# A gated recurrence on eight cores: the first chunk of x in two transfers, and first products of 256 columns

## The chip, the cores and the metric

The kernel runs on the eight cores of one Trainium2 chip, as two dies of four cores. Each core takes 16 of the 128 sequences and works alone; no data passes between cores. The metric is the device time of one execution in microseconds, that of the slowest core. A core has five engines that run their own instruction streams and wait for each other by semaphores: TensorE (PE; its weight loads are listed as PEld), VectorE (DVE), ScalarE (ACT), GpSimd (POOL) and SyncE (SP), which here only issues transfers. TensorE's clock has two levels, 1.2 and 2.4 GHz, and starts at the lower.

## The reference

Three projections of x by matrices of 512 x 512, two gates by sigmoid, a normalised pair of gates, and a recurrence along time:

```python
forget_gate = jax.nn.sigmoid(jnp.einsum('bsd,hd->bsh', input_seq, W_f) + b_f)
input_gate = jax.nn.sigmoid(jnp.einsum('bsd,hd->bsh', input_seq, W_i) + b_i)
gate_sum = forget_gate + input_gate + EPS
forget_norm = forget_gate / gate_sum
input_norm = input_gate / gate_sum
candidate = jnp.einsum('bsd,hd->bsh', input_seq, W_h) + b_h
new_info = input_norm * candidate
log_cumprod = jnp.cumsum(jnp.log(forget_norm + EPS), axis=1)
...
hidden = jnp.cumsum(scaling * new_info, axis=1)
hidden = hidden + jnp.exp(log_cumprod) * initial_hidden[:, None, :]
x = x + hidden
```

x is 128 sequences of 128 steps by 512 features, float32.

## The kernel before

A core's 16 sequences form four groups of four (512 tokens, TOK). The 512 features of x are four chunks of 128 (KC, the contraction), the 512 hidden features four blocks (HC). A unit is one group and one hidden block, so there are 16 units; each has a tile of 128 x 512 in PSUM for FORGET, INPUT and CAND: 48 tiles. `order` lists them: first both gates of all units, then all candidates.

To keep float32 accuracy, x and W are each split in a high part (rounded to float32r by a cast) and a low part (the rest, by a subtraction). A chunk of a tile takes three products: high W x high x, high W x low x, low W x high x. A tile is 4 chunks x 3 = 12 products, each 512 columns wide, each with its own weight load.

The start of the program is what the change touches. SyncE issues the first loads in one queue: x's chunk 0 of group 0 (`x_tile`, 258 KB), the first half of W's chunk 0 (`raw[0][:, FIRST_W]`, 128 KB, enough for the two gates of unit 0), its second half, W's chunk for the other pair of hidden blocks (`load_w(KC)`), then x and W of chunks 1, 2 and 3 by turns. In the trace W lands in a tile named weight. VectorE casts x's chunk 0 (L457) and subtracts (L466); ScalarE casts W's first half chunk (L348), its second half and the other W chunks (L367) and x's chunks 1 to 3 (L344); VectorE makes the low parts of W (L490, L497) and x (L466).

TensorE first runs warm-ups, products into a bank not yet in use: two of constant ones, six of a constant called ripple, and after x's chunk 0 has landed two more (L711). Then `first_gates` does chunk 0 of the eight tiles of units 0 to 3 (24 products: for unit 0, then the rest of its pair, then the other pair), then chunks 1 to 3 of the first four tiles (`first_part`, L716). From there `project` takes the tiles in order (L755 to L757). ScalarE applies the sigmoids as tiles get ready, VectorE does the recurrence as scans.

The waits that govern chunk 0 and the first products of chunk 1: `first_x_high` and `first_w_high` (both casts), `x_low_ready`, `first_w_low`, then `w_high_ready` counted in the order in which W's chunks come. ScalarE's and VectorE's streams are written out by hand in the same order.

Of the kernel before, what the change touches and what calls it, by code (L numbers as in the profile page):

```python
# [38 lines left out]
WARM_UPS = 6  # L39
# [17 lines left out]
def build(nc, x, x_rows, w_gates, w_cand, bias_in, cond_in, out):  # L57
    ctx = ExitStack()
    with ctx:  # L59
# [37 lines left out]
        first_x_loaded = [sem(f"first_x_loaded{c}") for c in range(KC)]  # L97
# [20 lines left out]
        first_x_high = sem("first_x_high")  # L118
        x_high_ready = sem("x_high_ready")
# [85 lines left out]

        def late(n):
# [18 lines left out]
        def _(sp):  # L225
# [115 lines left out]
        def _(act):  # L341
            def split_high(c):
                act.wait_ge(first_x_loaded[c], 16)
                nc.scalar.copy(steps(x_high[:, 0, c, :]), behind_pads(x_tile[:, c, :])).then_inc(x_high_ready, 1)  # L344

# [50 lines left out]
            def bias_candidate(k, j):  # L396
                u = 2 * k + j
                act.wait_ge(logits_ready, place[u, CAND] + 1)
                if k < 2:

                    act.wait_ge(x_low_ready, KC)
# [13 lines left out]
            first_weights_high()  # L415
            for c in range(KC):
# [37 lines left out]
        def _(dve):  # L454
            def first_high():
                dve.wait_ge(first_x_loaded[0], 16)
                nc.vector.tensor_copy(  # L457
                    steps(x_high[:, 0, 0, :]), behind_pads(x_tile[:, 0, :])
                ).then_inc(first_x_high, 1)

            def first_low(c):
# [9 lines left out]
            def second_high():  # L471
                dve.wait_ge(second_x_loaded[1], 16)

                dve.wait_ge(x_high_ready, KC)
# [4 lines left out]
            def second_low(i):  # L479
                dve.wait_ge(x_high_ready, KC + i)  # L480
# [155 lines left out]
            first_high()  # L636
            for c in range(KC):
                first_low(c)
                if c == 0:
                    first_weights_low()  # L640
# [47 lines left out]
        def _(pe):  # L688
# [24 lines left out]
            def first_part(tiles, c, low_w, low_x):  # L713
                for u, kind in tiles:
# [3 lines left out]
                        start=c == 0 and not (low_w or low_x), stop=c == KC - 1 and low_w,  # L718
                    )
                    if c == KC - 1 and low_w:  # L720
                        done.then_inc(logits_ready, 1)

            def first_gates():
# [5 lines left out]
                first_part(unit, 0, low_w=False, low_x=False)  # L729
                pe.wait_ge(x_low_ready, 1)  # L730
# [98 lines left out]
```

## Time and profile before

| | |
|---|---|
| runs shown | 145.53, 146.33, 165.05 us (median 146.33) |
| profiled execution, time | 144.52 us |
| profiled execution, span of the slowest core (core 0) | 142.9 us |
| spans of the eight cores | 141.4 to 142.9 us |
| TensorE busy, core 0 | 135.7 us, 95% |
| VectorE busy, core 0 | 118.2 us, 83% |
| ScalarE busy, core 0 | 85.0 us, 59% |

The span runs from the first to the last instruction of a core; the time also has what lies around it, 1.6 us here. Ends of TensorE's products are modelled and overlap, so that the distance from one start to the next, and not the duration, tells the pace.

### The profile page before, as it was taken

To read this page: it belongs to the slowest core of one execution; us is meant where nothing else is said; L and a number is where in the kernel's file an instruction comes from. 1 tells how busy PE (TensorE), PEld (TensorE's weight loads), DVE (VectorE), ACT (ScalarE), POOL (GpSimd) and SP (SyncE) were. 2 spreads that over 40 slices of the span, in tenths; PEclk is the share of its full clock that TensorE was granted. 3 is DMA by queue.
4 is the path that set the end of the run, shared out by engine and by line. 5 is a ranking of instruction groups with operands and counts; after the bars stand their busy time and mean duration, and the time that the engine had idled before them with its cause. 6 is when DMAs were issued, how large, how long until landed. Compare 5 with 4: busy or idle time off the path is not lost.

```text
span 142.9 us, 1916 instructions; the slowest of 8 cores (141.4 to 142.9 us)
## 1 busy us (share of the span) xinstructions
PE 135.7 (95%) x586; PEld 109.7 (77%) x586; DVE 118.2 (83%) x106; ACT 85.0 (59%) x96; POOL 25.4 (18%) x40
## 2 busy tenths in 40 slices
PE   6899999999999999999999999999999999999940
PEld 2388888888888888888888888888888888888820
DVE  0555756699798898899899879879999999999991
ACT  3336579999999999969879779768513210000000
POOL 7100050015024033040040020020022212142000
PEclk9999999999999999999999999999999999999996
DMA  3999839997997999999267345345029878999731
GB/s 89 247 216 323 295 55 312 252 284 100 199 241 125 191 224 203 183 238 170 51 168 132 149 46 102 148 46 104 7 22 179 112 129 107 120 134 161 151 148 74
DMA packets 6922, 22.29 MB, mean 156 GB/s; under 512 B 1024, under 2 KB 1280, under 8 KB 6144
## 3 DMA queue, kind: packets, MB, share of 16 engines
q0 software_dynamic: 3024, 13.69, 54.7%
q1 hardware_dynamic: 3888, 8.48, 18.0%
q8 instruction: 5, 0.08, 0.2%
q14 instruction: 5, 0.04, 0.1%
HBM read 14.77 MB, written 7.40 MB: 155 GB/s over the span
## 4 chain that ended last, share of the span: by engine, by line
PE 90%; DMA 3%; DVE 2%; issue 1%; DVEq 1%; ACT 0%; SPq 0%; ACTq 0%
PE logits L757 27%; PE logits L756 27%; PE logits L755 27%; PE logits L716 10%; DMA weight<-w_gates_dram 3%; DVE retain L575 1%; DVE retain L620 1%; DVEq L59 0%; ACT wg_high L348 0%; SPq L235 0%; DVEq L617 0%; DVEq L618 0%; DVEq L552 0%; DVEq L572 0%; DVEq L573 0%
## 5 line engine op out<-in xcount | busy, mean ns | idle before, releaser
L755 PE MATMUL logits<-x_high,wg_high 128*128 128x512 f32 x108 | 42.0, 389 | 0.0
L756 PE MATMUL logits<-x_low,wg_high 128*128 128x512 f32 x108 | 42.0, 389 | 0.0
L757 PE MATMUL logits<-x_high,wg_low 128*128 128x512 f32 x108 | 42.0, 389 | 0.0
L755 PE MATMUL logits<-x_high,wc_high 128*128 128x512 f32 x64 | 24.9, 389 | 0.0
L756 PE MATMUL logits<-x_low,wc_high 128*128 128x512 f32 x64 | 24.9, 389 | 0.0
L757 PE MATMUL logits<-x_high,wc_low 128*128 128x512 f32 x64 | 24.9, 389 | 0.0
L755 PEld LDWEIGHTS logits<-x_high,wg_high 128*128 128x128 f32 x108 | 20.3, 188 | 4.2
L756 PEld LDWEIGHTS logits<-x_low,wg_high 128*128 128x128 f32 x108 | 20.3, 188 | 4.2
L757 PEld LDWEIGHTS logits<-x_high,wg_low 128*128 128x128 f32 x108 | 20.3, 188 | 4.1
L529 DVE TENSOR_TENSOR_SCAN state<-retain,start_at 128x1032 f32<-128x1032 f32 x8 | 18.5, 2307 | 2.9 <-ACT retain L392 2.9
L539 DVE TENSOR_TENSOR_SCAN total<-retain,ones_at 128x516 f32<-128x516 f32 x16 | 19.4, 1215 | 0.0
L295 POOL DMA_DIRECT2D state<-x_rows_dram x8 | 6.9, 864 | 65.8 <-DVE state L529 65.8
L755 PEld LDWEIGHTS logits<-x_high,wc_high 128*128 128x128 f32 x64 | 12.0, 188 | 2.5
L756 PEld LDWEIGHTS logits<-x_low,wc_high 128*128 128x128 f32 x64 | 12.0, 188 | 2.5
L757 PEld LDWEIGHTS logits<-x_high,wc_low 128*128 128x128 f32 x64 | 12.0, 188 | 2.5
L375 ACT ACTIVATE weight<-logits,bias 128x512 f32<-128x512 f32 x16 | 11.0, 686 | 4.8 <-PE logits L757 4.8
L516 DVE TENSOR_TENSOR forget<-forget,total 128x1024 f32<-128x1024 f32 x8 | 9.8, 1226 | 3.3 <-ACT total L384 3.2
L506 DVE TENSOR_TENSOR total<-forget,weight 128x1024 f32<-128x1024 f32 x8 | 9.7, 1209 | 3.2 <-ACT weight L375 3.2
L404 ACT ACTIVATE x_tile<-logits,bias 128x512 f32<-128x512 f32 x8 | 5.5, 686 | 11.4 <-PE logits L757 11.4
L375 ACT ACTIVATE forget<-logits,bias 128x512 f32<-128x512 f32 x16 | 10.9, 679 | 1.0 <-PE logits L716 1.0
L409 ACT ACT_TABLE_LOAD x8 | 10.3, 1283 | 1.2 <-PEq L784 1.1
L382 ACT ACTIVATE total<-total,eps 128x1024 f32<-128x1024 f32 x8 | 9.2, 1145 | 2.1 <-DVE total L506 1.9
(58 smaller groups left out, 162.3 us busy)
## 6 DMA issues: line engine op xcount, KB each, us to landing
state<-x_rows_dram POOLq DMA_DIRECT2D x8, 516.0 KB, 6.5
out_dram<-state SPq DMA_DIRECT2D x6, 516.0 KB, 5.0
x_high<-x_dram POOLq DMA_DIRECT2D x2, 1024.0 KB, 7.6
x_low<-x_dram POOLq DMA_DIRECT2D x2, 1024.0 KB, 9.7
weight<-w_gates_dram SPq DMA_DIRECT2D x7, 256.0 KB, 8.4
out_dram<-state POOLq DMA_DIRECT2D x3, 516.0 KB, 6.3
x_tile<-x_rows_dram SPq DMA_DIRECT2D x4, 258.0 KB, 6.3
state<-x_rows_dram SPq DMA_DIRECT2D x2, 516.0 KB, 8.1
```

Source lines behind the costliest of these rows:

```text
L295: pool.dma_start(state[:, k % 2, :, :], x_rows[g, :, 2 * q : 2 * q + 2, :], accum_op=ALU.add).then_inc(x_added[k], 16)
L375: nc.scalar.activation(to, bank_of(u, kind)[:, :], ACT.Sigmoid, bias=bias[:, kind, h : h + 1]).then_inc(gates_ready, 1)
L382: nc.scalar.activation(t, t, ACT.Ln, bias=eps[:, 0:1]).then_inc(log_sum_ready, 1)
L409: nc.scalar.preload_act_table_set("sigmoid_and_others")
L506: nc.vector.tensor_tensor(sums(k), flat(forget[:, k % 2, :, :]), flat(weight[:, k, :, :]), ALU.add,).then_inc(gate_sum_ready, 1)
L516: nc.vector.tensor_tensor(t, t, sums(k), ALU.mult).then_inc(forget_normed, 1)
L529: nc.vector.tensor_tensor_scan(flat(state[:, k % 2, :, :]), flat(retain[:, k % 2, :, :]), flat(start_at[:, :, :]), 0.0, ALU.mult, ALU.add, ...
L539: nc.vector.tensor_tensor_scan(total[:, k % 2, j, ::-1], retain[:, k % 2, j, ::-1], ones_at[:, j, ::-1], 1.0, ALU.mult, ALU.add,).then_inc ...
L716: done = nc.tensor.matmul(bank_of(u, kind)[:, :], low if low_w else high, (x_low if low_x else x_high)[:, 0, c, :], start=c == 0 and not ( ...
L755: nc.tensor.matmul(bank[:, :], high, xh, start=c == 0, stop=False)
L756: nc.tensor.matmul(bank[:, :], high, xl, start=False, stop=False)
L757: done = nc.tensor.matmul(bank[:, :], low, xh, start=False, stop=c == KC - 1)
```

## The change

x's chunk 0 of group 0 comes in two transfers of two sequences each (129 KB), with W's first half chunk between them. VectorE casts and subtracts the first two sequences alone; ScalarE gets a cast for the other two, behind that of W's first half chunk, and VectorE a second subtraction. TensorE's first six products (unit 0's two gates, chunk 0) become twelve of 256 columns, six on each half. Of the six ripple warm-ups ahead of x's landing four are left, and the two after it now wait for the first half only. The counts of some semaphores shift accordingly, and the halves are counted by `first_x_low` and `half_x_loaded`.

```diff
-WARM_UPS = 6
+WARM_UPS = 4
...
+        def first_rows(i):
+            return x_tile[:, 0, 2 * i * PAD : 2 * (i + 1) * PAD]
+
+        def first_half(t, i):
+            return t[:, 0, 0, 2 * i * TIME : 2 * (i + 1) * TIME]
+
+        def first_half_of(bank, i):
+            return bank[:, 2 * i * TIME : 2 * (i + 1) * TIME]
...
             for c in range(KC):
-                sp.dma_start(x_tile[:, c, :], x_rows[0, :, c, :]).then_inc(first_x_loaded[c], 16)
                 if c == 0:
+                    sp.dma_start(first_rows(0), x_rows[0, :, 0, 0 : 2 * PAD]).then_inc(half_x_loaded[0], 16)
                     sp.dma_start(raw[0][:, FIRST_W], w_source(0)[:, FIRST_W]).then_inc(first_w_loaded, 16)
+                    sp.dma_start(first_rows(1), x_rows[0, :, 0, 2 * PAD : ROW]).then_inc(half_x_loaded[1], 16)
                     sp.dma_start(raw[0][:, REST_W], w_source(0)[:, REST_W]).then_inc(w_loaded[0], 16)
                     load_w(KC)
                 else:
+                    sp.dma_start(x_tile[:, c, :], x_rows[0, :, c, :]).then_inc(first_x_loaded[c - 1], 16)
                     load_w(c)
...
+            def second_half_high():
+                act.wait_ge(half_x_loaded[1], 16)
+                nc.scalar.copy(steps(first_half(x_high, 1)), behind_pads(first_rows(1))).then_inc(x_high_ready, 1)
...
             load_sigmoid()
             first_weights_high()
+            second_half_high()
...
+            def half_low(i):
+                if i == 0:
                     dve.wait_ge(first_x_high, 1)
                 else:
-                    dve.wait_ge(x_high_ready, c)
+                    dve.wait_ge(x_high_ready, 1)
+                nc.vector.tensor_tensor(
+                    steps(first_half(x_low, i)), behind_pads(first_rows(i)),
+                    steps(first_half(x_high.bitcast(F32), i)), ALU.subtract,
+                ).then_inc(first_x_low, 1)
...
-            first_high()
+            first_half_high()
+            half_low(0)
+            first_weights_low()
+            half_low(1)
             for c in range(KC):
-                first_low(c)
-                if c == 0:
-                    first_weights_low()
+                if c >= 1:
+                    first_low(c)
                 weights_low(c)
...
+            def half_part(tiles, i, low_w, low_x):
+
+                for u, kind in tiles:
+                    high, low = weights_of(u, kind, 0)
+
+                    nc.tensor.matmul(
+                        first_half_of(bank_of(u, kind), i), low if low_w else high,
+                        first_half(x_low if low_x else x_high, i),
+                        start=i == 0 and not (low_w or low_x), stop=False, skip_group_check=True,
+                    )
...
                 pe.wait_ge(first_x_high, 1)
                 pe.wait_ge(first_w_high, 1)
-                first_part(unit, 0, low_w=False, low_x=False)
-                pe.wait_ge(x_low_ready, 1)
-                first_part(unit, 0, low_w=False, low_x=True)
+                half_part(unit, 0, low_w=False, low_x=False)
+                pe.wait_ge(first_x_low, 1)
+                half_part(unit, 0, low_w=False, low_x=True)
                 pe.wait_ge(first_w_low, 1)
-                first_part(unit, 0, low_w=True, low_x=False)
+                half_part(unit, 0, low_w=True, low_x=False)
+                pe.wait_ge(x_high_ready, 1)
+                half_part(unit, 1, low_w=False, low_x=False)
+                half_part(unit, 1, low_w=True, low_x=False)
+                pe.wait_ge(first_x_low, 2)
+                half_part(unit, 1, low_w=False, low_x=True)
...
-            pe.wait_ge(first_x_loaded[0], 16)
+            pe.wait_ge(half_x_loaded[0], 16)
             warm_up(columns, CAST_WARM_UPS)
             first_gates()
```

SyncE's first issues before (weight is where W lands, weights come from w_gates_dram):

```order
L235 DMA x_tile<-x_rows_dram 128x516
L237 DMA weight<-w_gates_dram 128x256
L238 DMA weight<-w_gates_dram 128x256
L227 DMA weight<-w_gates_dram 128x512
L235 DMA x_tile<-x_rows_dram 128x516
```

and in the changed kernel:

```order
L249 DMA x_tile<-x_rows_dram 128x258
L250 DMA weight<-w_gates_dram 128x256
L251 DMA x_tile<-x_rows_dram 128x258
L252 DMA weight<-w_gates_dram 128x256
L240 DMA weight<-w_gates_dram 128x512
L255 DMA x_tile<-x_rows_dram 128x516
```

W's first half chunk keeps its second place with half of x ahead of it, and all that follows is one issue further back.

TensorE's stream before, from the last two warm-ups to the second half of W's chunk 0 (ripple is the warm-ups' constant):

```order
L711 MATMUL logits<-ripple 128x512 [waits first_x_loaded0]
L711 MATMUL logits<-ripple 128x512
L716 MATMUL logits<-x_high,wg_high 128x512 [waits first_x_high,first_w_high]
L716 MATMUL logits<-x_high,wg_high 128x512
L716 MATMUL logits<-x_low,wg_high 128x512 [waits x_low_ready]
L716 MATMUL logits<-x_low,wg_high 128x512
L716 MATMUL logits<-x_high,wg_low 128x512 [waits first_w_low]
L716 MATMUL logits<-x_high,wg_low 128x512
L716 MATMUL logits<-x_high,wg_high 128x512 [waits w_high_ready]
```

and in the changed kernel, the same place:

```order
L741 MATMUL logits<-ripple 128x512 [waits half_x_loaded0]
L741 MATMUL logits<-ripple 128x512
L760 MATMUL logits<-x_high,wg_high 128x256 [waits first_x_high,first_w_high]
L760 MATMUL logits<-x_high,wg_high 128x256
L760 MATMUL logits<-x_low,wg_high 128x256 [waits first_x_low]
L760 MATMUL logits<-x_low,wg_high 128x256
L760 MATMUL logits<-x_high,wg_low 128x256 [waits first_w_low]
L760 MATMUL logits<-x_high,wg_low 128x256
L760 MATMUL logits<-x_high,wg_high 128x256 [waits x_high_ready]
L760 MATMUL logits<-x_high,wg_high 128x256
L760 MATMUL logits<-x_high,wg_low 128x256 x2
L760 MATMUL logits<-x_low,wg_high 128x256 [waits first_x_low]
```

Six products of 512 columns have become twelve of 256, with two more waits among them, for the cast and the subtraction of x's second half; the products for the second half of W's chunk 0 follow as before.

## Rows read from the trace of the kernel before

**Rows 1.** The page, core 0: busy times, chain by engine, one weight-load group

```profile
PE 135.7 (95%) x586; PEld 109.7 (77%) x586; DVE 118.2 (83%) x106; ACT 85.0 (59%) x96; POOL 25.4 (18%) x40
...
PE 90%; DMA 3%; DVE 2%; issue 1%; DVEq 1%; ACT 0%; SPq 0%; ACTq 0%
...
L755 PEld LDWEIGHTS logits<-x_high,wg_high 128*128 128x128 f32 x108 | 20.3, 188 | 4.2
```

**Rows 2.** Waits of TensorE, core 0: waited for, us in total, times, longest

```profile
PE logits L711 <- PEq L784: 1.1, 1, 1.1
PE logits L716 <- ACT wg_high L348: 0.5, 1, 0.5
```

**Rows 3.** Timeline, core 0: start, duration (us), engine, line, operation, [idle before <- releaser]

```profile
1.06 0.38 SPq L235 DMA_DIRECT2D x_tile<-x_rows_dram  x1
...
1.48 0.43 SPq L237 DMA_DIRECT2D weight<-w_gates_dram  x1
...
1.90 3.62 PE L711 MATMUL logits<-ripple 128*128 128x512 bf16 x8
...
2.90 0.43 SPq L235 DMA_DIRECT2D x_tile<-x_rows_dram  x1
...
3.94 0.43 DVE L457 CAST x_high<-x_tile 128x512 fp32r<-128x512 f32 x1 [2.48 <-DMA x_tile<-x_rows_dram]
...
5.48 0.40 ACT L348 CAST wg_high<-weight 128x256 fp32r<-128x256 f32 x1 [3.15 <-DMA weight<-w_gates_dram]
...
6.03 1.14 PE L716 MATMUL logits<-x_high,wg_high 128*128 128x512 f32 x2 [0.51 <-ACT wg_high L348]
...
7.01 0.62 PE L716 MATMUL logits<-x_low,wg_high 128*128 128x512 f32 x2
...
8.51 0.62 ACT L344 CAST x_high<-x_tile 128x512 fp32r<-128x512 f32 x1 [1.73 <-DMA x_tile<-x_rows_dram]
```

**Rows 4.** Timeline at product 25: core 0 (one row), core 7 (two), core 5 (one)

```profile
12.02 1.07 PE L716 MATMUL logits<-x_high,wg_high 128*128 128x512 f32 x4
...
11.06 0.62 ACT L367 CAST wg_high<-weight 128x512 fp32r<-128x512 f32 x1
...
11.83 1.17 PE L716 MATMUL logits<-x_high,wg_high 128*128 128x512 f32 x4 [0.20 <-ACT wg_high L367]
...
10.83 1.17 PE L716 MATMUL logits<-x_high,wg_high 128*128 128x512 f32 x4
```

**Rows 5.** Timeline, core 0: the last product

```profile
136.92 0.39 PE L757 MATMUL logits<-x_high,wc_low 128*128 128x512 f32 x1
```

**Rows 6.** Timeline, core 0, at the lower clock: a warm-up's load, then first products

```profile
2.33 0.15 PEld L711 LDWEIGHTS logits<-ripple 128*128 128x128 bf16 x1 [0.28 <-issue]
...
6.60 0.57 PE L716 MATMUL logits<-x_high,wg_high 128*128 128x512 f32 x1
...
6.60 0.33 PEld L716 LDWEIGHTS logits<-x_low,wg_high 128*128 128x128 f32 x1
```

**Rows 7.** Timeline, the start: core 7 (three rows), core 6 (the last row)

```profile
5.02 0.43 DVE L457 CAST x_high<-x_tile 128x512 fp32r<-128x512 f32 x1 [3.56 <-DMA x_tile<-x_rows_dram]
...
5.32 0.41 ACT L348 CAST wg_high<-weight 128x256 fp32r<-128x256 f32 x1 [2.97 <-DMA weight<-w_gates_dram]
...
5.87 0.70 PE L716 MATMUL logits<-x_high,wg_high 128*128 128x512 f32 x2 [0.22 <-ACT wg_high L348]
...
3.90 0.43 DVE L457 CAST x_high<-x_tile 128x512 fp32r<-128x512 f32 x1 [2.44 <-DMA x_tile<-x_rows_dram]
```

**Rows 8.** Timeline, core 0, the steady stream: products and the load between

```profile
20.18 0.39 PE L755 MATMUL logits<-x_high,wg_high 128*128 128x512 f32 x1
20.19 0.19 PEld L756 LDWEIGHTS logits<-x_low,wg_high 128*128 128x128 f32 x1
...
20.41 0.39 PE L756 MATMUL logits<-x_low,wg_high 128*128 128x512 f32 x1
```

**Rows 9.** Timeline, core 7: the last two warm-ups

```profile
5.06 0.59 PE L711 MATMUL logits<-ripple 128*128 128x512 bf16 x2 [0.59 <-DMA x_tile<-x_rows_dram]
```

More of the change, by code:

```diff
@@ L95, in build @@
         ]
-        first_x_loaded = [sem(f"first_x_loaded{c}") for c in range(KC)]
+        half_x_loaded = [sem(f"half_x_loaded{i}") for i in range(2)]
+        first_x_loaded = [sem(f"first_x_loaded{c}") for c in range(1, KC)]
         second_x_loaded = [sem(f"second_x_loaded{i}") for i in range(2)]
@@ L118, in build @@
         first_x_high = sem("first_x_high")
+        first_x_low = sem("first_x_low")
         x_high_ready = sem("x_high_ready")
@@ L342, in split_high @@
             def split_high(c):
-                act.wait_ge(first_x_loaded[c], 16)
+                act.wait_ge(first_x_loaded[c - 1], 16)
                 nc.scalar.copy(steps(x_high[:, 0, c, :]), behind_pads(x_tile[:, c, :])).then_inc(x_high_ready, 1)
+            def second_half_high():
+                act.wait_ge(half_x_loaded[1], 16)
+                nc.scalar.copy(steps(first_half(x_high, 1)), behind_pads(first_rows(1))).then_inc(x_high_ready, 1)
             def first_weights_high():
@@ L399, in bias_candidate @@
                 if k < 2:
-                    act.wait_ge(x_low_ready, KC)
+                    act.wait_ge(x_low_ready, KC - 1)
+                    act.wait_ge(first_x_low, 2)
                 else:
@@ L454, in _, with first_half_high, first_low @@
         def _(dve):
-            def first_high():
-                dve.wait_ge(first_x_loaded[0], 16)
+            def first_half_high():
+                dve.wait_ge(half_x_loaded[0], 16)
                 nc.vector.tensor_copy(
-                    steps(x_high[:, 0, 0, :]), behind_pads(x_tile[:, 0, :])
+                    steps(first_half(x_high, 0)), behind_pads(first_rows(0))
                 ).then_inc(first_x_high, 1)
-            def first_low(c):
-                if c == 0:
+            def half_low(i):
+                if i == 0:
                     dve.wait_ge(first_x_high, 1)
                 else:
-                    dve.wait_ge(x_high_ready, c)
+                    dve.wait_ge(x_high_ready, 1)
[3 more added lines that the diff above has]
+                ).then_inc(first_x_low, 1)
+            def first_low(c):
+                dve.wait_ge(x_high_ready, c + 1)
                 nc.vector.tensor_tensor(
@@ L472, in second_high @@
                 dve.wait_ge(second_x_loaded[1], 16)
-                dve.wait_ge(x_high_ready, KC)
+                dve.wait_ge(x_high_ready, KC + 1)
                 nc.vector.tensor_copy(
@@ L479, in second_low @@
             def second_low(i):
-                dve.wait_ge(x_high_ready, KC + i)
+                dve.wait_ge(x_high_ready, KC + 1 + i)
                 nc.vector.tensor_tensor(
@@ L718, in first_part @@
                         start=c == 0 and not (low_w or low_x), stop=c == KC - 1 and low_w,
+                        skip_group_check=u == 0,
                     )
@@ L740, in first_gates @@
                 for c in range(1, KC):
-                    pe.wait_ge(x_high_ready, c)
+                    pe.wait_ge(x_high_ready, c + 1)
                     pe.wait_ge(w_high_ready, w_split(c))
                     first_part(order[0:4], c, low_w=False, low_x=False)
-                    pe.wait_ge(x_low_ready, c + 1)
+                    pe.wait_ge(x_low_ready, c)
                     first_part(order[0:4], c, low_w=False, low_x=True)
@@ L776, in _ @@
                 if u == HC and kind == FORGET:
-                    pe.wait_ge(x_low_ready, KC + 2)
+                    pe.wait_ge(x_low_ready, KC + 1)
                 if u > HC and u % HC == 0 and kind == FORGET:
```

1 line of the change is left out of this document (removed).

## The prediction, made before the changed kernel had run

> **What bounds the kernel now.** I read the page first: TensorE is busy 95% of the span, and the chain that ended last is 90% PE with a short stretch of DMA in it [rows 1]. The list of TensorE's waits on the slowest core holds only two entries: the start of the program, and 0.5 us for the cast of W's first half chunk [rows 2]. So the time is the start of TensorE's stream of products, plus the stream, plus a tail. Next I followed the start in core 0's timeline [rows 3]: SyncE issues x's first chunk at 1.06 and W's first half chunk at 1.48; x is there at 3.94 (VectorE's cast starts), W at 5.48 (ScalarE's cast starts), and the first product starts at 6.03, 0.55 after W.
>
> The time is that of the slowest of eight cores, so I read the same stretch on the others. After its first 24 products (chunk 0) a core comes to chunk 1, and from there the stream keeps its pace: on core 0 product 25 starts at 12.02 and the last one at 136.92 [rows 4, 5]. The program has 48 tiles of 12 products, 576, so these are 551 gaps in 124.90 us, 0.2267 each. **I need only ask when product 25 starts on the latest core.** It is 12.02 on core 0, 11.83 on core 7, 10.83 on core 5 [rows 4].
>
> They are late for different reasons. Core 0 ran its first products at the lower clock: the second started 0.57 after the first [rows 3, 6]. Core 7 does not owe its product 25 to its start at all: TensorE stood there until ScalarE had cast W's chunk 1 (11.06 + 0.62 = 11.68), and started 0.15 later, with a wait of 0.20 on record [rows 4]. Four products that follow such a stop take 1.17 where four in the stream take 1.07, so a restart costs 0.10; core 5 shows the same 1.17. On such cores an earlier start only makes this wait longer.
>
> **The change, part by part.**
>
> *The transfers.* W's issue stays second, at 1.48, but 129 KB of x lie ahead of it and not 258 KB. The bytes up to W's end are then about those that x's whole chunk had before, so I take W's new landing to be x's old one: 3.94 on core 0, 5.02 on core 7, 3.90 on core 6, the earliest [rows 3, 7]. It can hardly land sooner after its own issue than the quickest first transfer did (3.90 - 1.06 = 2.84), so not before 4.32. W thus lands at 4.32 to 5.02, and the first product starts 0.55 later: at 4.87 on core 0 and 5.57 on core 7, against 6.03 and 5.87, that is 1.16 and 0.30 earlier. The bounds are no gain, if W does not move, and 1.16. The extra transfer costs SyncE one issue, 0.42 (1.06 to 1.48), by which every later load is issued later. But x's chunk 1 was issued at 2.90 and its cast began at 8.51 [rows 3]: it queues for bytes, not for its issue, and the bytes are the same. I take nothing, and 0.42 as the other end.
>
> *Products of 256 columns.* Six products of 512 columns become twelve of 256. No row has a product of 256 columns, so I bound it. From below: half the steady spacing, 0.113 each; twelve cost 1.36, what the six cost now. From above: the full 0.227; twelve cost 2.72. Which of them it is depends on the weight load, one for each product. It takes 188 ns on average [rows 1], starts with the product ahead of it (20.19 against 20.18) and ends 0.03 before the next product starts (20.41) [rows 8]. The load thus nearly fills the spacing already, and halving the columns does not halve it. I take 0.20, nearest to the load's row: twelve cost 2.40, **1.04 more** than now. At the lower clock a load takes 0.33 [rows 6], so there I take 0.38. The Trainium skill ("TensorE: Matmul & The Clock Gate", section "LDWEIGHTS (loading the stationary operand)") gives a weight load as its columns over 1.2, by which I estimate 107 ns for 128. The trace disagrees, with its 188 ns; by the page the halves would be bound by columns and cost nothing more.
>
> *Warm-ups.* Two fewer take 0.86 off TensorE ahead of the products (0.43 apart: the second load at 2.33 goes with a product 0.43 after the first, at 1.90, [rows 3, 6]). Core 0's eight ran to 5.52 (1.90 + 3.62), so with W in hand at 4.32 all eight would stand in the way. Four ripples end at 1.90 + 4 x 0.43 = 3.62, and the last two, after x's first half, end at 4.5 to 5. So the removal gains nothing by itself; it makes room for the earlier start. It opens gaps like the one that core 7 has now, 0.59 idle ahead of its last two warm-ups; those took 0.59 together, less than two spacings of 0.43, so the clock was up there all the same [rows 9]. I take nothing.
>
> *Casts and subtractions.* VectorE's first cast and subtraction halve, and come early enough. ScalarE gets one cast of 256 columns more, 0.40 by the like one of W [rows 3], between W's two half chunks. Its cover is idle time: ScalarE stood 1.73 idle ahead of x's chunk 1 on core 0 [rows 3]. With that cover gone, W's chunk 1 would be cast 0.40 later, and so would product 25 come on core 7. x's second half has about the bytes ahead of it that W's first half had (5.32 to 5.48 on these two cores, [rows 3, 7]); cast, it is there some 0.5 later, when TensorE is just through its first six halves. Bounds 0 and 0.5; I take 0.
>
> *The sum* for product 25: start + 12 x 0.20 + 18 x 0.2267 (4.08) + 0.10 for the restart.
> Core 7: 5.57 + 2.40 + 4.08 + 0.10 = 12.15, so there TensorE and no longer the cast (11.83) would set it.
> Core 0: start 4.87 and the lower clock until about 6.9, as now (the third product starts at 7.01, and from there all are quick, [rows 3]). These 2.0 us hold 5.3 halves, and 6.7 more take 1.34: 4.87 + 2.0 + 1.34 + 4.08 + 0.10 = 12.39.
> Against 12.02 that is +0.13 to +0.37; I **take +0.25**. On the profiled execution (span 142.9, time 144.52) it gives 144.8. The runs shown were 145.53, 146.33 and one far out at 165.05. With the profiled 144.52 the mean of the undisturbed three is 145.5, and the median shown, 146.33, is their upper end. I forecast 145.5 + 0.25 = **145.7 us: no change that a measurement can tell** (2%, 2.9 us, is about what a measurement of this kernel can tell from no change).
> With the bounds of the halves in place of 0.20: 0.113 gives core 7 an own time of 11.11, so the cast holds it at 11.83, and the change is -0.19; 0.227 gives core 7 12.47 and core 0, with 0.43 at the lower clock, about 12.7: +0.7.
>
> **Rivals.**
> *A. Columns decide, and the halves cost nothing.* For it: a product streams twice the columns of a half. Against it: the load's 188 ns. Then W's chunk 1 decides on cores like 7: -0.2, or +0.2 if the 0.42 of issue comes through: 145.3 to 145.7. What the start gained is gone by product 25.
> *B. W does not land sooner.* For it: on core 7 x and W came only 0.30 apart (5.02 and 5.32, [rows 7]), so the bytes ahead are not all that holds W back. Then the start stays, and the halves are paid in full: core 7 5.87 + 2.40 + 4.08 + 0.10 = 12.45, core 0 12.02 + 1.04 = 13.06: +0.4 to +1.0, 145.9 to 146.5.
> *C. Slower: TensorE's clock rises later*, since more idle time stands between the last warm-up and the first products. Against it: core 7's gap [rows 9]. A microsecond at the lower clock does about half the products (0.43 against 0.227), so it costs 0.5. From a rise 0.5 us later on it outweighs the other terms; 3 us later gives +1.5, 147.2; to be slower by 2% the rise would have to be about 5 us later.
> *D. Faster:* halves without cost, and the loads of chunk 1 landing 0.5 sooner on every core, 145.0. Nothing in the order of the bytes speaks for it.
>
> **Chances.** Forecast (the halves bound by their loads, W sooner; 145.4 to 146.2) 0.48, A 0.22, B 0.13, C 0.12, D 0.05. All but the far end of C lie within 2%. The range adds the spread of single runs: from 144.5 - 0.2 to 146.3 + 0.9, **144.3 to 147.2**. The most that the start could give is 1.16, so faster by 2% has 0.01; slower by 2% has 0.03 (C); within 2% has 0.96.
>
> **What would show it.** In the profile of the changed kernel: ScalarE's first cast starts at 4.3 to 5.0 (else B). Twelve products of 256 columns stand about 0.20 apart (0.11: A). The lower clock is gone by about 7 us on every core (else C). Product 25 of the latest core starts at 12.0 to 12.5; if waits for W's chunk 1 stand on most cores, the loads decide and A is right. A spacing other than 0.2267 after product 25 would make the whole argument wrong, since I carry the rest of the stream over untouched.

## The result, and the profile after

| | before | changed |
|---|---|---|
| median of the runs | 145.5 us | 145.62 us |
| ratio of the changed kernel to the one before, 95% interval | | 1.0048 [1.0025, 1.0071] |
| profiled span of the slowest core | 142.9 us | 143.7 us |
| first product, mean of eight cores | 5.77 us | 4.77 us |
| cast of x's chunk 1, mean of eight cores | 9.53 us | 10.44 us |
| product 25, mean / latest core | 11.53 / 12.02 us | 12.07 / 12.72 us |
| last product to the end, mean of eight cores | 5.67 us | 6.02 us |

The ratio is worth 0.0048 x 145.5 = 0.70 us, with bounds of 0.36 and 1.03. It lies far within 2%, but its interval excludes no change: the kernel became slower by about half a per cent. (The medians are over all executions, of which 3 of 22 before and 1 of 22 after the change were disturbed and took about 165 us; the ratio leaves those out, and without them the means are 145.28 and 145.71.) The first products do start a microsecond sooner, and product 25 comes no sooner for it: 12.07 in the mean, after 11.53 here and 12.04 in a second profile of the kernel before (among the experiments).

The page of the changed kernel, slowest core (core 4), answers [rows 1]:

```profile
span 143.7 us, 1935 instructions; the slowest of 8 cores (142.1 to 143.7 us)
...
PE 135.2 (94%) x590; PEld 109.8 (76%) x590; DVE 118.6 (82%) x107; ACT 85.5 (59%) x97; POOL 25.4 (18%) x40
...
PE 85%; DMA 5%; DVE 2%; issue 2%; SPq 1%; ACT 1%; DVEq 1%; ACTq 0%
```

TensorE is as busy as before. In the chain that ended last its share fell from 90 to 85% and that of DMA rose from 3 to 5%. The longest piece of DMA in the chain, before (core 0) and changed (core 4; start, duration):

```profile
1.48 3.92 DMA weight<-w_gates_dram
...
3.39 7.37 DMA x_tile<-x_rows_dram
```

Before, the chain goes back to W's first half chunk, issued at 1.48; now it goes back to x's chunk 1, issued at 3.39. TensorE's waits say the same (cores 0, 1, 4 and 7; columns as in [rows 2]):

```profile
PE logits L760 <- ACT x_high L363: 1.2, 1, 1.2
...
PE logits L746 <- ACT wg_high L386: 1.2, 2, 1.0
...
PE logits L746 <- ACT wg_high L386: 1.3, 1, 1.3
...
PE logits L746 <- ACT wg_high L386: 1.4, 1, 1.4
```

Seven of eight cores now wait 0.4 to 1.35 us for W's chunk 1 ahead of product 25 (core 1's 1.2 is 0.95 there and 0.26 at an earlier chunk); core 0, the eighth, waits 1.2 us for x's second half in the middle of its new first products. Before, core 0 had one wait of 0.5 [rows 2] and core 7 one of 0.20 at product 25 [rows 4].

The timeline of core 7, for [rows 7] and [rows 4] (first products and weight loads, then the casts of chunk 1 and product 25):

```profile
3.88 0.41 ACT L367 CAST wg_high<-weight 128x256 fp32r<-128x256 f32 x1 [1.54 <-DMA weight<-w_gates_dram]
4.43 0.56 PE L760 MATMUL logits<-x_high,wg_high 128*128 128x256 f32 x2
...
5.33 0.31 PEld L760 LDWEIGHTS logits<-x_high,wg_high 128*128 128x128 f32 x2
5.56 0.30 PEld L760 LDWEIGHTS logits<-x_high,wg_low 128*128 128x128 f32 x2
...
5.44 0.40 PE L760 MATMUL logits<-x_high,wg_high 128*128 128x256 f32 x2
5.68 0.40 PE L760 MATMUL logits<-x_high,wg_low 128*128 128x256 f32 x2
5.91 0.40 PE L760 MATMUL logits<-x_low,wg_high 128*128 128x256 f32 x2
6.15 0.63 PE L746 MATMUL logits<-x_high,wg_high 128*128 128x512 f32 x2
...
10.18 0.62 ACT L359 CAST x_high<-x_tile 128x512 fp32r<-128x512 f32 x1 [3.48 <-DMA x_tile<-x_rows_dram]
10.99 0.62 ACT L386 CAST wg_high<-weight 128x512 fp32r<-128x512 f32 x1 [0.20 <-DMA weight<-w_gates_dram]
...
11.76 1.17 PE L746 MATMUL logits<-x_high,wg_high 128*128 128x512 f32 x4 [1.35 <-ACT wg_high L386]
```

W's cast starts at 3.88 (5.32 before) and the first product at 4.43 (5.87 before): 1.44 gained. Pairs of 256-column products start at 5.44, 5.68, 5.91 and the next group at 6.15: 0.71 / 6 = 0.118 each. Then the gain is waited away: product 25 stands at 11.76, against 11.83.

Core 1 has the latest product 25 (its casts of chunk 1, product 25, and its last product):

```profile
11.30 0.62 ACT L359 CAST x_high<-x_tile 128x512 fp32r<-128x512 f32 x1 [2.65 <-DMA x_tile<-x_rows_dram]
11.96 0.62 ACT L386 CAST wg_high<-weight 128x512 fp32r<-128x512 f32 x1
12.72 1.17 PE L746 MATMUL logits<-x_high,wg_high 128*128 128x512 f32 x4 [0.95 <-ACT wg_high L386]
...
137.74 0.39 PE L805 MATMUL logits<-x_high,wc_low 128*128 128x512 f32 x1
```

Here ScalarE stands 2.65 idle until x's chunk 1 lands at 11.30, then casts x and W in turn, and TensorE follows. From product 25 on (137.74 - 12.72) / 551 = 0.2269 each, the stream's pace of before.

Core 1 is not the slowest core, though: its span is 143.28. The slowest is core 4, with product 25 and the last product at these times; the last two lines are the transfers of the results that SyncE issues, on core 4 and on core 1 (KB each, median us from issue to landing):

```profile
12.26 1.17 PE L746 MATMUL logits<-x_high,wg_high 128*128 128x512 f32 x4 [1.30 <-ACT wg_high L386]
...
137.25 0.39 PE L805 MATMUL logits<-x_high,wc_low 128*128 128x512 f32 x1
...
out_dram<-retain SPq DMA_DIRECT2D x4, 258.0 KB, 3.1
...
out_dram<-retain SPq DMA_DIRECT2D x4, 258.0 KB, 2.1
```

Core 4's span of 143.72 is 0.80 above that of core 0 before (142.92). Product 25 gives 0.24 of this (12.26 against 12.02), the stream 0.10, and the stretch from the last product to the end 0.47 (6.47 against 6.00; on core 1 it is 5.54). VectorE's last scan starts 1.5 after the last product on all three, so the difference lies in the landing of the results. The latest product 25 alone does not tell the time.

Chunk 1's transfers came late. The same window just after the start on core 0, before, changed, and in a_whole6 (an experiment below; busy times by engine, granted clock, DMA share, GB/s):

```profile
4.00:5.50 1.50, 1.50 (x4) 0.29 (x2) 1.06 (x2) 0.02 (x1) 0.00 (x0) 1.00 1.00 281
```

```profile
4.00:5.50 1.50, 1.44 (x8) 0.89 (x6) 0.89 (x3) 0.27 (x1) 0.00 (x0) 1.00 0.47 136
```

```profile
4.00:5.50 1.50, 1.35 (x4) 0.14 (x2) 0.61 (x2) 0.00 (x0) 0.00 (x0) 1.00 0.94 313
```

Core 0's DMA engines are busy 0.47 of this window in the changed kernel, although SyncE had started seven issues by 4.00. Over eight cores it is 179 GB/s after 245, but the second profile of the kernel before has 185, so this window by itself does not show what the split does; the time at which chunk 1 is cast does (x1 in the table below).

### The profile page after: what moved, and what is told of

It is laid out like the page before. It is cut to its first block, busy times and chain, and to the rows that moved or that the text cites. A ratio compares the mean times of both kernels' runs of the same rounds, so it can differ in the third digit from the quotient of the medians.

```text
span 143.7 us, 1935 instructions; the slowest of 8 cores (142.1 to 143.7 us)
## 1 busy us (share of the span) xinstructions
PE 135.2 (94%) x590; PEld 109.8 (76%) x590; DVE 118.6 (82%) x107; ACT 85.5 (59%) x97; POOL 25.4 (18%) x40
## 4 chain that ended last, share of the span: by engine, by line
PE 85%; DMA 5%; DVE 2%; issue 2%; SPq 1%; ACT 1%; DVEq 1%; ACTq 0%
PE logits L804 27%; PE logits L803 26%; PE logits L805 26%; PE logits L746 6%; DMA x_tile<-x_rows_dram 5%; DVE retain L603 1%; DVE retain L648 1%; DVEq L59 0%; ACT wg_high L386 0%; ACT x_high L359 0%; SPq L240 0%; SPq L252 0%; SPq L250 0%; SPq L251 0%; SPq L249 0%
## 5 line engine op out<-in xcount | busy, mean ns | idle before, releaser
L575 DVE TENSOR_TENSOR weight<-weight,total 128x1024 f32<-128x1024 f32 x8 | 9.8, 1223 | 0.7
```

The lines of the kernel that those rows point to most:

```text
L575: nc.vector.tensor_tensor(t, t, padded(total[:, k % 2, :, :]), ALU.mult).then_inc(weight_ready, 1)
```

## The experiments

Each ratio is to the kernel before, timed on the same chip, with its 95% interval. "x1" is the start of the cast of x's chunk 1, mean of eight cores of one profile. The latest product 25 is that of one execution too, and scatters by more than 1 us between executions of one kernel. "Mean span" is steadier: the record lists the span of every core in every execution, and this is their mean, over the eight cores and the executions that the ratio uses, less that of the kernel before timed beside it, with a 95% interval. For the changed kernel the spans of the kernel before timed beside it are not on record; its mean span is 143.16, that of the kernel before 142.65 to 142.80 on three chips. Letters of theories in a quoted expectation belong to that expectation alone.

| kernel | x's chunk 0 | x1, us | latest product 25, us | ratio | mean span, us |
|---|---|---|---|---|---|
| before, profiled again | whole | 9.91 | 13.36 | 1.0 [0.9973, 1.0027] | +0.02 ± 0.16 |
| b_halves | whole | 9.98 | 13.46 | 1.0011 [0.998, 1.0042] | +0.05 ± 0.20 |
| b_warm4 | whole | 9.45 | 13.68 | 1.0045 [1.0025, 1.0065] | +0.55 ± 0.15 |
| b_warm_more | whole | 9.61 | 12.24 | 0.9985 [0.9925, 1.0045] | -0.05 ± 0.48 |
| b_actq | whole | 9.81 | 14.13 | 1.0058 [1.0025, 1.009] | +0.47 ± 0.19 |
| b_merge | whole | 9.80 | 14.29 | 1.0038 [0.9994, 1.0083] | +0.18 ± 0.32 |
| b_merge_warm | whole | 9.42 | 13.62 | 1.0001 [0.9934, 1.0069] | +0.04 ± 0.34 |
| b_wfirst | whole | 10.08 | 14.40 | 1.004 [1.0001, 1.0078] | +0.60 ± 0.19 |
| a_whole6 | whole | 9.96 | 13.22 | 1.0021 [0.9988, 1.0054] | +0.14 ± 0.14 |
| changed kernel | split | 10.44 | 12.72 | 1.0048 [1.0025, 1.0071] | about +0.4 |
| a_warm6 | split | 11.03 | 13.16 | 1.0058 [1.0025, 1.009] | +0.79 ± 0.18 |
| a_dvex1 | split | 10.84 | 13.79 | 1.0066 [1.0029, 1.0102] | +1.02 ± 0.20 |
| a_actq | split | 10.52 | 13.72 | 1.009 [1.0048, 1.0132] | +0.82 ± 0.23 |
| a_merge | split | 10.56 | 12.99 | 1.0072 [1.0031, 1.0112] | +0.78 ± 0.28 |
| b_cols | split | 10.62 | 15.16 | 1.0082 [1.0051, 1.0113] | +0.94 ± 0.16 |
| b_parts | split | 10.98 | 14.30 | 1.0124 [1.0083, 1.0164] | +1.20 ± 0.34 |

(b_wsplit has 1.0018 [0.9986, 1.0049] and +0.12 ± 0.24; its one profile, of 147.36 us, is not used.)

**The halves by themselves.** b_halves: the kernel before, with the twelve products of 256 columns and nothing else of the change.

```diff
...
-                first_part(unit, 0, low_w=False, low_x=False)
+                half_part(unit, 0, low_w=False, low_x=False)
...
+                half_part(unit, 1, low_w=False, low_x=False)
+                half_part(unit, 1, low_w=True, low_x=False)
+                half_part(unit, 1, low_w=False, low_x=True)
...
```

> The kernel before with its first six products as twelve of 256 columns, and nothing else. If halves cost nothing (starts 0.118 apart, as in the changed kernel's trace), 1.000; by the step of the prediction, 0.20 each and 1.04 us in all, up to 1.007.

1.0011, no difference. Its timeline, core 2, products of 256 columns with their loads:

```profile
7.02 0.40 PE L733 MATMUL logits<-x_high,wg_high 128*128 128x256 f32 x2
7.26 0.40 PE L733 MATMUL logits<-x_high,wg_low 128*128 128x256 f32 x2
7.50 0.40 PE L733 MATMUL logits<-x_low,wg_high 128*128 128x256 f32 x2
7.74 0.63 PE L722 MATMUL logits<-x_high,wg_high 128*128 128x512 f32 x2
...
6.91 0.30 PEld L733 LDWEIGHTS logits<-x_high,wg_high 128*128 128x128 f32 x2
7.14 0.31 PEld L733 LDWEIGHTS logits<-x_high,wg_low 128*128 128x128 f32 x2
```

They start 0.12 apart, about half the steady spacing. Two loads take 0.30 together, not 2 x 0.188, and the second pair starts at 7.14, before the first has ended (6.91 + 0.30 = 7.21). Loads overlap each other, so their duration is not their pace.

**The start by itself.** a_warm6: the changed kernel with the two ripple warm-ups put back.

```diff
-WARM_UPS = 4
+WARM_UPS = 6
```

> The changed kernel with six ripple warm-ups again ahead of x's first half. Theory (loads): product 25 waits for W's chunk 1 on most cores, so TensorE's later start (some 0.9 us) is taken out of that wait; the time stays at that of the changed kernel, 1.005 of the kernel before, and the wait for W's chunk 1 is 0.5 to 0.9 us shorter. Rival (clock): the two missing warm-ups kept the lower clock longer; then putting them back makes it 0.3 to 0.7 us faster than the changed kernel.

The first product moves from 4.77 to 5.28 in the mean, and the ratio, 1.0058, cannot be told from that of the changed kernel. All eight cores wait for W's chunk 1 (0.52 to 2.07). The wait did not become shorter, as the theory said: it is 1.15 in the mean of the eight cores and was 0.74, because chunk 1 came later still in this profile (x1 11.03). The half microsecond at the start gives nothing that the ratios show; the rival, 0.3 to 0.7 us faster with the warm-ups back, is not borne out.

**The split by itself.** b_cols splits x's chunk 0 by sequences as the change does, b_parts by partitions (rows of memory stay whole); W stays behind both, the products stay whole.

```diff
-                sp.dma_start(x_tile[:, c, :], x_rows[0, :, c, :]).then_inc(first_x_loaded[c], 16)
+                if c == 0:
+                    for i in range(2):
+                        cols = slice(2 * i * PAD, 2 * (i + 1) * PAD)
+                        sp.dma_start(x_tile[:, 0, cols], x_rows[0, :, 0, cols]).then_inc(first_x_loaded[0], 16)
...
```

> The kernel before with x's chunk 0 in two transfers of 256 columns one after the other, and nothing else: one issue more, rows of 1032 bytes for 2064. Theory (loads): the cast of x's chunk 1 starts 0.5 to 0.9 us later than before, product 25 waits for it on most cores, 1.002 to 1.005 of the kernel before. Rival (the new order, with W between, or the products do it): no later, 1.000.

> The kernel before with x's chunk 0 in two transfers of 64 partitions each: one issue more, but rows of 2064 bytes as before. Theory (loads), by way of the issue: as late as with two transfers by columns, 1.002 to 1.005. By way of the small rows: no later than before, 1.000.

Both are slower than either expectation had it: 1.0082, and 1.0124, which is beyond the changed kernel's interval too. Chunk 1 is late in both (x1 10.62 and 10.98), and W's first half comes late as well: the first product starts at 6.83 and 6.55 in the mean, 5.77 before. Late W weighs more here: on the latest core of either profile TensorE does not wait for chunk 1 at all. The size of the rows is not needed for the delay, since b_parts keeps them whole. b_cols, core 4, shows what else follows from a late W (timeline, then the granted clock, 0.50, in a window):

```profile
7.48 0.40 ACT L353 CAST wg_high<-weight 128x256 fp32r<-128x256 f32 x1 [5.13 <-DMA weight<-w_gates_dram]
...
8.03 0.70 PE L721 MATMUL logits<-x_high,wg_high 128*128 128x512 f32 x2 [2.50 <-ACT wg_high L353]
...
10.38 1.06 PE L721 MATMUL logits<-x_low,wg_high 128*128 128x512 f32 x2
11.24 1.06 PE L721 MATMUL logits<-x_high,wg_low 128*128 128x512 f32 x2
```

```profile
10.00:12.00 2.00, 2.00 (x6) 0.50 1.02 231
```

TensorE stood 2.50 us idle and ran its first products quickly; then the granted clock fell to 0.50, the level of 1.2 GHz, and products stand 0.43 apart (10.38 to 11.24 for two).

b_wsplit splits another of the first transfers, W's chunk for the other pair, instead:

```diff
-                    load_w(KC)
+                    for i in range(2):
+                        cols = slice(2 * P * i, 2 * P * (i + 1))
+                        sp.dma_start(W_TILES[KC][2][:, cols], w_source(KC)[:, cols]).then_inc(w_loaded[KC], 16)
...
```

> The kernel before with the fourth transfer (W's chunk for the other pair of hidden blocks) in two halves of 256 columns: as many transfers ahead of x's chunk 1 as with x's chunk 0 in two, but x whole. If any early transfer more does it, the flow of bytes dips between 4 and 5.5 us, some 500 to 650 KB per core have come by 5.5 and the time is 1.005 to 1.008 of the kernel before. If it is the split of x (the first transfer), about 730 KB by 5.5 as in the kernel before, and 1.000 to 1.002.

1.0018: one issue more, and no difference that can be measured. So the extra issue of 0.4 us is not the cost.

**Is it SyncE, or the number of transfers?** a_actq lets ScalarE issue x's second half, so that SyncE has as few issues as before; a_merge loads W's chunk 0 in one transfer, so that the changed kernel has as many transfers as the one before.

```diff
-                    sp.dma_start(first_rows(1), x_rows[0, :, 0, 2 * PAD : ROW]).then_inc(half_x_loaded[1], 16)
...
+            act.dma_start(first_rows(1), x_rows[0, :, 0, 2 * PAD : ROW]).then_inc(half_x_loaded[1], 16)
```

> The changed kernel with the transfer of x's second half issued by ScalarE, ahead of its table load, instead of by SyncE: as many transfers, but SyncE's later issues stand where they stood before the change. Theory S (the place in SyncE's stream counts): the cast of x's chunk 1 is back at about 9.5 (mean of the cores), product 25 about 0.7 us sooner than in the changed kernel, 0.998 to 1.001 of the kernel before. Theory N (the number of transfers counts, whoever issues them): the cast stays at 10.4 or later and the time at 1.005.

> The changed kernel with W's chunk 0 in one transfer between the two halves of x: as many transfers as the kernel before. Theories S and N alike: the loads of chunk 1 come as in the kernel before (cast of x's chunk 1 at 9.5 in the mean, against 10.4), product 25 then 0.5 to 0.9 us sooner than in the changed kernel: 0.997 to 1.001 of the kernel before. If the number of transfers is not what made chunk 1 late, 1.005.

x1 stays at 10.52 and 10.56, and the ratios at 1.009 and 1.0072. Neither explains the delay. The like edits of the kernel before, W's first half chunk issued by ScalarE (b_actq), and W's chunk 0 in one transfer (b_merge):

> The kernel before with the transfer of W's first half chunk issued by ScalarE, ahead of its table load: the same number of transfers, one issue less on SyncE. Theory S: W lands 0.4 us sooner and the loads of chunk 1 come 0.4 to 1 us sooner; product 25 0.4 to 0.7 us sooner, 0.995 to 0.998 of the kernel before. Theory N: chunk 1 comes as before, cores that wait for it gain nothing, 0.998 to 1.000.

> The kernel before with W's chunk 0 in one transfer and not in two: one transfer fewer. Theories S and N alike: the loads of chunk 1 come 0.5 to 1 us sooner than before (cast of x's chunk 1 at 8.5 to 9.0 in the mean), while the first product starts 0.2 to 0.5 us later, since it waits for the whole of W's chunk; the two cancel about, 0.998 to 1.002. If one transfer more or less does nothing to chunk 1, the cast stays at 9.5 and the time is 1.001 to 1.003 by the later start.

leave x1 at 9.8, but are not faster: 1.0058 and 1.0038. b_actq is slower than either of its theories had it; in its profile x's chunk 0 was cast at 5.32 in the mean of the cores, 4.41 before. In b_merge the first 24 products took 6.6 to 7.2 us on cores 0, 2 and 5, which points to the clock (below).

**Is it the small first transfer?** b_wfirst puts W's half chunk first and leaves x whole.

> The kernel before with the first two loads swapped: W's first half chunk (128 KB) goes first, x's chunk 0 (258 KB, whole) second; the last two warm-ups wait for W. No load is split further and the number of transfers is unchanged. Theory S (splitting x's chunk 0 itself delays what follows): chunk 1 of x is cast at about 9.4 to 10.0 us in the mean of the cores, as in the kernels that leave x whole, and the ratio to the kernel before is 0.998 to 1.004. Theory F (the queue must start with a large transfer; a small first one makes the flow of bytes dip): chunk 1 of x is cast at 10.4 us or later, W's chunk 1 at 11.2 or later, and the ratio is 1.005 to 1.009.

x1 at 10.08 lies just over the one expectation and clearly under the other; the ratio, 1.004, is the upper end of the one, and its interval reaches into both. Its latest product 25, 14.40, is core 0's, where TensorE stood 1.75 idle for x's cast and then ran at 0.50 granted clock. By the mean span (+0.60) the swap is not free, but on four cores the first 24 products took 7.0 to 7.4 us, which points to the clock. It speaks, weakly, against the small first transfer as the cause of the late chunk 1.

**The split taken out of the changed kernel.** a_whole6 is a_warm6 with x's chunk 0 in one transfer again; half casts and half products stay.

```diff
...
-                    sp.dma_start(first_rows(0), x_rows[0, :, 0, 0 : 2 * PAD]).then_inc(half_x_loaded[0], 16)
+                    sp.dma_start(x_tile[:, 0, :], x_rows[0, :, 0, :]).then_inc(first_x_all, 16)
...
-                    sp.dma_start(first_rows(1), x_rows[0, :, 0, 2 * PAD : ROW]).then_inc(half_x_loaded[1], 16)
...
```

> The changed kernel with six ripple warm-ups again, and x's chunk 0 in one transfer again; the products of 256 columns, the two half casts and the two half subtractions stay. It differs from a_warm6 (ratio 1.0058, x's chunk 1 cast at 11.0 in the mean, first product at 5.28) by the split transfer alone. Theory S (the split of x's transfer is what costs): x's chunk 1 is cast at 9.4 to 10.0, the first product starts at 5.6 to 6.1, and the ratio to the kernel before is 0.999 to 1.003. Rival O (the order of casts and subtractions or the halves cost): x's chunk 1 comes as in S, but the ratio stays at 1.004 to 1.008. Rival N (something else in the changed kernel slows the loads): x's chunk 1 at 10.4 or later, ratio 1.004 or more.

x1 falls from 11.03 to 9.96, the first product goes from 5.28 back to 5.96, and the ratio is 1.0021, not to be told from 1. As expected if the split is the cause. The two ratios' intervals overlap, but the mean spans part the two kernels: +0.14 ± 0.14 against +0.79 ± 0.18, so the split transfer by itself costs 0.65 ± 0.22 us of a core's span. In the two profiles, 1.09 apart in mean span, product 25 makes up 0.47 (12.19 against 12.66 in the mean), and the stretch from the last product to the end 0.62 (5.69 against 6.31). Over all profiles of the table and the first one of before, x1 is 9.42 to 10.08 in ten with x whole and 10.44 to 11.03 in seven with x split, without overlap.

**The cast on another engine.** a_dvex1: the changed kernel, with x's chunk 1 cast by VectorE, so that W's chunk 1 need not queue behind it on ScalarE.

```diff
...
+            def next_high():
+                dve.wait_ge(first_x_loaded[0], 16)
+                nc.vector.tensor_copy(
+                    steps(x_high[:, 0, 1, :]), behind_pads(x_tile[:, 1, :])
+                ).then_inc(next_x_high, 1)
...
```

> The changed kernel with the cast of x's chunk 1 moved from ScalarE to VectorE, which stands idle there. Theory (loads): on cores where W's chunk 1 has landed by the time that ScalarE is through with x's chunk 1, product 25 comes up to 0.62 us sooner, on the others not at all; 0.2 to 0.5 us less than the changed kernel, 1.001 to 1.003 of the kernel before. Rival (products or clock set the end): no change, 1.005.

Nothing gained, 1.0066. Core 6:

```profile
11.33 0.43 DVE L495 CAST x_high<-x_tile 128x512 fp32r<-128x512 f32 x1 [2.58 <-DMA x_tile<-x_rows_dram]
11.96 0.62 ACT L387 CAST wg_high<-weight 128x512 fp32r<-128x512 f32 x1 [4.01 <-DMA weight<-w_gates_dram]
12.73 1.17 PE L758 MATMUL logits<-x_high,wg_high 128*128 128x512 f32 x4 [1.64 <-ACT wg_high L387]
```

ScalarE, free of x, waits 4.01 for W itself: the transfer binds, not the cast that stood ahead.

**The warm-ups.** b_warm4 takes the two ripple warm-ups from the kernel before; b_warm_more adds two behind x's landing.

```diff
-WARM_UPS = 6
+WARM_UPS = 4
```

> The kernel before with four ripple warm-ups for six, and nothing else. If the lower clock is left at the same time, 1.000. If the longer idle time ahead of the first products keeps the lower clock longer on some cores, their 24 products of chunk 0 take 6.5 to 7.2 us (before: 5.5 to 6.1), and the time is 1.002 to 1.006.

1.0045: this part of the change alone costs 0.65 us. Timelines of b_warm4, core 3, and below it core 0:

```profile
4.67 1.01 PE L711 MATMUL logits<-ripple 128*128 128x512 bf16 x2 [0.86 <-DMA x_tile<-x_rows_dram]
6.06 1.19 PE L716 MATMUL logits<-x_high,wg_high 128*128 128x512 f32 x2 [0.37 <-ACT wg_high L348]
7.05 1.06 PE L716 MATMUL logits<-x_low,wg_high 128*128 128x512 f32 x2
7.90 1.06 PE L716 MATMUL logits<-x_high,wg_low 128*128 128x512 f32 x2
8.76 1.06 PE L716 MATMUL logits<-x_high,wg_high 128*128 128x512 f32 x2
...
6.09 0.70 PE L716 MATMUL logits<-x_high,wg_high 128*128 128x512 f32 x2 [0.29 <-ACT wg_high L348]
6.63 0.62 PE L716 MATMUL logits<-x_low,wg_high 128*128 128x512 f32 x2
7.08 0.61 PE L716 MATMUL logits<-x_high,wg_low 128*128 128x512 f32 x2
```

Core 3 runs two products in 0.85, core 0 in 0.45. On four cores the first 24 products took 6.6 to 7.4 us, on the other four 5.53 to 5.56.

> The kernel before with four warm-ups, not two, after x's chunk 0 has landed. Theory K (idle time ahead of the first products costs clock, and the start is not what decides): the gap ahead of W's first cast closes, the first 24 products take about 5.5 us on nearly all cores, the latest product 25 comes 0.3 to 1 us sooner, and the ratio is 0.995 to 0.999. Rival L (the loads of chunk 1 decide before the clock does): the waits for W's chunk 1 grow by what the clock gives, ratio 0.999 to 1.002. Rival M (the warm-ups stand in the way of the products where W lands soon after x): ratio 1.002 to 1.004.

The 24 products took 5.5 to 5.9 us on all eight cores, and the latest product 25 stood at 12.24; the profile is as expected. The ratio, 0.9985, has a wide interval and does not show a gain.

b_merge_warm, the merged load of W with the two warm-ups more:

> The kernel before with W's chunk 0 in one transfer (one issue fewer) and four warm-ups, not two, after x's chunk 0 has landed. With two warm-ups the merged load brought x's chunk 1 no sooner than 9.8 us in its profile and the cores 0, 2 and 5 ran their first products at the lower clock; ratio 1.0038. Theory K (that clock was its loss): the first 24 products take about 5.5 us on nearly all cores, ratio 0.996 to 1.000. Rival (its loss was W's later landing, 1 us or so, with the start and not the clock): ratio 1.002 to 1.006 again.

Seven of eight cores ran their 24 products in 5.5 to 6.2 us, core 1 in 6.95. The ratio 1.0001 [0.9934, 1.0069] is inconclusive.

**The kernel before, again.**

> The kernel before once more, for a second profile: 1.000 by construction. If its first profile is typical, the cast of x's chunk 1 starts at about 9.5 in the mean of the cores, some 730 KB per core have come by 5.5 us, and the latest product 25 starts at 12 to 12.8.

Its time is that of before, but its latest product 25 is 13.36, not 12.02, and outside the 12 to 12.8 expected. Core 5 of this profile:

```profile
5.71 1.01 PE L711 MATMUL logits<-ripple 128*128 128x512 bf16 x2 [1.04 <-DMA x_tile<-x_rows_dram]
...
6.50 1.19 PE L716 MATMUL logits<-x_high,wg_high 128*128 128x512 f32 x2
7.49 1.05 PE L716 MATMUL logits<-x_low,wg_high 128*128 128x512 f32 x2
8.35 1.05 PE L716 MATMUL logits<-x_high,wg_low 128*128 128x512 f32 x2
```

The late clock happens in the kernel before as well, on some core of some executions.

## Why the prediction was right or wrong

- **"I need only ask when product 25 starts on the latest core": right for the stream, wrong for the tail.** The stream kept its pace, 0.2269. But the tail, carried over as the same on every core, runs from 5.50 to 6.47, and the slowest core (4) was not the one with the latest product 25 (1): 0.24 of its longer span comes from product 25 and 0.47 from the tail.
- **W lands sooner: right in sign, too small.** I held that it can hardly land before 4.32. The cast started at 3.75 on core 4, 2.25 after the issue at 1.50. The quickest first transfer (2.84) was no bound for a smaller one.
- **"I take 0.20 ... 1.04 more" for the halves: wrong.** They took 0.118 and cost nothing (b_halves, 1.0011); rival A had it. I read a duration, 188 ns, as a pace. The rule of the Trainium skill that I set aside ("TensorE: Matmul & The Clock Gate", "LDWEIGHTS (loading the stationary operand)"), columns over 1.2, led to the right outcome, columns decide, though the 107 ns that I estimate by it is still not the duration that the trace lists, 188 ns.
- **"It queues for bytes, not for its issue, and the bytes are the same. I take nothing, and 0.42 as the other end": wrong, and this decides.** The bytes are the same but came later: x1 by 0.91 against the first profile, 0.53 against the second, and seven of eight cores waited 0.42 to 1.35 for W's chunk 1 at product 25. Taking the split out of the transfer alone (a_whole6 against a_warm6) brings x1 from 11.03 to 9.96 and gives back 0.65 of the mean span. The "other end" for the issue was the wrong mechanism too, since b_wsplit has that issue and does not pay.
- **Core 7 by the sum, 12.15, "there TensorE and no longer the cast": wrong.** It was 11.76, and the cast set it, after a wait of 1.35. Core 0 came at 11.74, not 12.39. The two wrong terms (+1.04 for the halves, nothing for the loads) partly cancel, so it was luck that +0.25 came as near to +0.70 as it did.
- **x's second half, "Bounds 0 and 0.5; I take 0": right on six cores.** Its cast started at 5.38 in the mean, where the estimate had it (5.32 to 5.48). On core 0 it started at 6.26, and TensorE waited 1.20, more than the bound; on core 2 it waited 0.36.
- **Warm-ups "I take nothing": right for the changed kernel only.** There the loads decide (a_warm6 is not faster). In the kernel before the same edit costs 0.65: rival C's mechanism is real, and core 7's gap [rows 9] was a core where it went well. In b_warm4's profile it went well on four cores and not on the other four.
- **One profile as a base.** 12.02 as the latest product 25 was a favourable execution; another had 13.36, in a run with the same median time. The mean span of the profiled one is 142.15; over the 146 executions of this kernel that the experiments' ratios use it is 142.75, with a spread (standard deviation) of 0.22. Differences of 0.25 us between single profiles could not bear the sum.
- **The time itself,** 145.62, lies in the range. What I called no change is a loss of 0.5%, rival A's case (the start's gain waited away at product 25), with a dearer delay of the loads than its upper 0.42, and with a longer tail that no rival had.

## What to carry to other kernels

Before making a first transfer smaller, find the wait that ends last in the whole stage, here the second chunk's, and ask what the split does to the transfers behind it; the time of the first product is not the result. Take the cost of a weight load from the spacing of products, not from the load's duration. Here warm-ups that fill the time until the data land carried the clock into the first products (5.5 to 5.9 us for 24 products on all cores of b_warm_more, up to 7.4 in b_warm4), so removing some is no free edit. Compare edits of under 1% by the spans of all cores over all executions, and not by one profile.

## What was not expected of the hardware

Splitting the first transfer of x, by sequences or by partitions, on one queue or two, brought chunk 1 later by 0.5 to 1.5 us (x1 10.44 to 11.03, against 9.53 and 9.91 in the two profiles of the kernel before), while splitting a later transfer of W cost nothing measurable. In most of these profiles fewer bytes flowed between 4.0 and 5.5 us: 124 to 212 GB/s (means over eight cores) in the seven with x split, 185 to 266 in the ten with x whole. The ranges overlap, since the flow varies between executions of one kernel (245 and 185 in two profiles of before). Why the engines go idle while transfers are issued stays open; only that splitting x's transfer delays chunk 1 was shown.

The stretch from a core's last product to its end is not constant: 5.49 to 6.62 us in the profiles of the table and the first one of the kernel before. It goes with the neighbouring core. Where the last products of cores 0 and 1, 2 and 3, 4 and 5 or 6 and 7 start within 0.4 us of each other (each counted from its core's own start), it is 6.08 in the mean (46 cores); where 0.4 to 1.5 us lie between, 5.64 (64 cores). Pairing the cores in any of the six other such ways gives a difference of 0.12 at most. Six cores stand so close in the changed kernel and in a_warm6, two or none in the two profiles of the kernel before and in a_whole6. Whether the results of two neighbours hold each other up, and whether the late loads bring neighbours into step, was not tested.

The granted clock of a window is no measure of the first products. For b_warm4's core 3 the window from 8.0 to 9.6 us (columns as above) has it at 1.00, while the products in it, above, stand 0.43 apart, as at 1.2 GHz:

```profile
8.00:9.60 1.60, 1.60 (x5) 1.24 (x4) 0.20 (x1) 0.02 (x1) 0.00 (x0) 1.00 1.06 145
```

There the spacing must be read.
